# Attention scores by column: the causal mask added on DVE in PSUM, and three pairs of banks in turn

**Profile.** The page is one execution under the profiler, slowest core; times in us unless marked ns, Lnnn a source line. Parts: engine busy times, 40 slices in busy tenths (PEclk is TensorE's granted clock), DMA queues, the critical chain, the costliest instruction groups (busy, mean ns, idle before and its releaser), DMA issues. The chain is left out here.

```text
span 432.6 us, 8872 instructions; the slowest of 8 cores (419.6 to 432.6 us)
## 1 busy us (share of the span) xinstructions
PE 396.7 (92%) x3392; PEld 304.7 (70%) x3392; DVE 287.0 (66%) x862; ACT 216.3 (50%) x390; POOL 155.4 (36%) x182
## 2 busy tenths in 40 slices
PE   1799999999988999979999999999989989998974
PEld 0667774546677776547778888788878878887862
DVE  3546894243665884254778888878877877986741
ACT  1554224435651225741333756765665775666642
POOL 4400001001224100022425676665657665556430
PEclk9999997559995999998999999999999999999986
DMA  7993000000000000000000000000000000000000
GB/s 169 384 341 118 2 0 2 2 1 2 2 0 0 2 1 2 2 2 0 2 2 2 2 2 2 0 2 3 2 2 2 2 0 2 2 2 14 14 10 15
DMA packets 3770, 12.01 MB, mean 28 GB/s; under 512 B 272, under 2 KB 2576, under 8 KB 3472
## 3 DMA queue, kind: packets, MB, share of 16 engines
q1 hardware_dynamic: 3728, 11.44, 8.1%
HBM read 10.92 MB, written 0.52 MB: 26 GB/s over the span
## 5 line engine op out<-in xcount | busy, mean ns | idle before, releaser
L552 PE MATMUL ps<-s_ffn,hf 128*128 128x128 f32 x544 | 74.4, 282 | 4.5 <-DVE acc L1299 3.2
L552 PEld LDWEIGHTS ps<-s_ffn,hf 128*128 128x128 f32 x544 | 68.9, 196 | 11.4 <-issue 8.8
L1108 POOL TENSOR_TENSOR ln_v<-mv,s_start 128x2 f32<-128x2 f32 x40 | 7.8, 196 | 176.3 <-DVE mv L1224 175.3
L1155 POOL TENSOR_TENSOR rr<-rv,s_start 128x16 f32<-128x16 f32 x16 | 46.3, 2895 | 42.7 <-DVE rv L1479 42.7
L544 PE MATMUL ps<-xnT_high,up_high 128*128 128x512 f32 x88 | 47.8, 544 | 0.6 <-DVE acc L1299 0.6
L1464 DVE TENSOR_TENSOR Pr<-ps,s_attn 128x512 f32<-128x512 f32 x64 | 39.7, 683 | 8.3 <-PE ps L797 8.2
L915 ACT ACTIVATE hf<-ps 128x512 f32<-128x512 f32 x32 | 19.0, 599 | 47.9 <-PE ps L546 47.9
L935 ACT ACTIVATE Pr<-ps 128x768 f32<-128x768 f32 x32 | 25.6, 811 | 33.7 <-PE ps L636 33.4
L1035 ACT ACT_TABLE_LOAD x31 | 39.8, 1283 | 0.6
L546 PE MATMUL ps<-xnT_high,low_ffn 128*128 128x512 f32 x88 | 35.8, 406 | 0.0
L545 PE MATMUL ps<-xnT_low,up_high 128*128 128x512 f32 x88 | 35.7, 405 | 0.0
(11 more groups left out here) (147 smaller groups left out, 848.8 us busy)
## 6 DMA issues: line engine op xcount, KB each, us to landing
s_attn<-w_attn SPq DMA_DIRECT2D x1, 3402.0 KB, 20.7
s_ffn<-w_ffn SPq DMA_DIRECT2D x1, 2944.0 KB, 28.6
s_ffn<-w_ffn SPq DMA_DIRECT2D x2, 768.0 KB, 10.2
s_attn<-w_attn SPq DMA_DIRECT2D x1, 580.5 KB, 8.0
s_late<-w_late SPq DMA_DIRECT2D x1, 528.0 KB, 11.0
x_in<-x SPq DMA_DIRECT2D x2, 256.0 KB, 9.7
s_ffn<-w_ffn SPq DMA_DIRECT2D x2, 256.0 KB, 6.8
out<-R SPq DMA_DIRECT2D x4, 128.0 KB, 2.1
```

Source lines behind the costliest of these rows:

```text
L552: last = mm(dst[:, i * P:(i + 1) * P], lhs[j][:, k * P:(k + 1) * P], rhs_blocks[j], start=(j == 0), stop=(j == n - 1))
L1155: G.tensor_tensor(rr[:, :], rv[:, :], W["minus_half"][:, :], ALU.pow).then_inc(var_root, 1)
```

**Starting point.**

- time, median of 3 runs: 431.37 us (428.05 to 431.77)
- profiled execution, its own time: 434.38 us
- its span, slowest core (core 1): 432.6 us
- spans of cores 0 to 7: 420.5, 432.6, 419.6, 420.9, 425.5, 423.4, 421.4, 421.1 us
- mean granted PE clock, cores 0 to 7: 0.978, 0.939, 0.978, 0.975, 0.966, 0.979, 0.974, 0.978

**Task.**

```python
xn = _layernorm(x)
x = x + attn0(xn) + moe0(xn)        # attn0: 16 heads of 8, ALiBi bias, causal
xn = _layernorm(x)
x = x + retention_layers(xn) + moe1(xn)
# attn0
scores = jnp.einsum('bhtd,bhsd->bhts', q, k) * scale
scores = scores + bias[None]        # -slope * |t - s|, and -inf where s > t
attn = jax.nn.softmax(scores, axis=-1)
out = jnp.einsum('bhts,bhsd->bhtd', attn, v)
```

**Patch.** The two mask products of a column are taken out of PE's work. DVE adds the mask, now float32 and 256 wide, to the middle 256 elements of both banks in place, and ACT waits for that instead of for PE. The columns rotate over banks 0-1, 2-3 and 6-7; the rows stay as they were. One wait is added in add_ffn.

```diff
--- before.py
+++ after.py
@@ -38,8 +38,8 @@
     "start": ("ident", "gate0", "bias0", "iota", "eps", "minus_half"),
     "ffn0": ("experts0",),
     "fold": ("wvT1", "centre"),
-    "attn0": ("wk", "wq", "wv", "bias_q", "bias_k", "split_q", "split_k"),
-    "attn0_bf": ("pos", "pos_rows", "ident_bf", "mask_q", "mask_k"),
+    "attn0": ("wk", "wq", "wv", "bias_q", "bias_k", "split_q", "split_k", "mask_k"),
+    "attn0_bf": ("pos", "pos_rows", "ident_bf", "mask_q"),
     "late0": ("wo", "sum_rows", "spread"),
     "attn1": ("wqkvg", "ln_s", "ln_b", "gate1", "rope_own", "rope_other", "parity", "head_mask", "causal", "gn_s", "gn_b",
               "wo1", "w11", "w21"),
@@ -83,7 +83,7 @@
     c["ident"] = np.eye(P, dtype=f)
     c["ident_bf"] = bf16_bits(np.eye(P, dtype=f))
     later = np.where(p[None] > p[:, None], f(BIG), f(0))
-    c["mask_q"], c["mask_k"] = bf16_bits(later), bf16_bits(np.ascontiguousarray(later.T))
+    c["mask_q"], c["mask_k"] = bf16_bits(later), np.concatenate([later.T, later.T], 1)
 
     c["sum_rows"] = (p[:, None] == 32 * (np.arange(32)[None] % 4) + DH0).astype(f)
     c["spread"] = np.concatenate([(p[:, None] == 32 * q + p[None] // 32) for q in range(4)], 1).astype(f)
@@ -259,8 +259,8 @@
     for i, piece in enumerate(order):
         kind = piece[0]
         if kind in ("row", "col"):
-            where[piece] = [2 * turn, 2 * turn + 1]
-            turn = 1 - turn
+            where[piece] = [[0, 1], [2, 3], [6, 7]][turn]
+            turn = (turn + 1) % (2 if kind == "row" else 3)
         elif kind == "proj":
             where[piece] = [piece[2] % 4]
             turn = 0
@@ -404,7 +404,7 @@
         up_ps, hid_ready, down_ps, down_added = sem("up_ps"), sem("hid_ready"), sem("down_ps"), sem("down_added")
         kq0_ps, high_ready, split_ready, v_ps, v_ready = sem("kq0_ps"), sem("high_ready"), sem("split_ready"), sem("v_ps"), sem("v_ready")
         rows_ps, rows_max, max_wide, maxT_ps, q_shifted = sem("rows_ps"), sem("rows_max"), sem("max_wide"), sem("maxT_ps"), sem("q_shifted")
-        cols_ps, exp_ready, pv_ps, pv_copied = sem("cols_ps"), sem("exp_ready"), sem("pv_ps"), sem("pv_copied")
+        cols_ps, cols_masked, exp_ready, pv_ps, pv_copied = sem("cols_ps"), sem("cols_masked"), sem("exp_ready"), sem("pv_ps"), sem("pv_copied")
         sums_ps, sums_inv, spread_ps, o_ready, y0_ps, y0_added = (sem(n) for n in ("sums_ps", "sums_inv", "spread_ps", "o_ready", "y0_ps", "y0_added"))
 
         in_stats, in_root, xn_ready, xh0_ready = sem("in_stats"), sem("in_root"), sem("xn_ready"), sem("xh0_ready")
@@ -630,11 +630,8 @@
                     for j in range(2):
                         rows = slice(32 * (r0 + j), 32 * (r0 + j) + 32)
                         first = b * T + (1 - i) * P
-                        mm(banks[:, j, i * T:(i + 1) * T], Kg[rows, g, first:first + P], Qg[rows, g, half(b)], start=(i == 0), stop=False,
-                           skip_group_check=True)
-                for j in range(2):
-                    last = mm(banks[:, j, P:P + T].rearrange("p (k t) -> p k t", k=2), ident_bf, twice(W["mask_k"]), start=False, stop=True,
-                              skip_group_check=True)
+                        last = mm(banks[:, j, i * T:(i + 1) * T], Kg[rows, g, first:first + P], Qg[rows, g, half(b)], start=(i == 0), stop=(i == 1),
+                                  skip_group_check=True)
                 last.then_inc(cols_ps, 1)
 
             def pv(piece, p, G):
@@ -928,7 +925,7 @@
                 A(Vx[:, :, :, 0:DH0], bank[5].rearrange("p (k h d) -> p k h d", k=NT, h=H0), ACT.Copy).then_inc(v_ready, 1)
 
             def col(piece, p, n):
-                act.wait_ge(cols_ps, 16 * p + n + 1)
+                act.wait_ge(cols_masked, 16 * p + n + 1)
                 if 16 * p + n >= 4:
                     act.wait_ge(pv_ps, 8 * p + n // 2 - 1)
                 slot = 2 * (n % 4)
@@ -1323,6 +1320,11 @@
                 link(V.tensor_scalar(high, src, -1.0, None, ALU.mult))
                 V.scalar_tensor_tensor(rest, src, -1.0, high, ALU.mult, ALU.subtract).then_inc(max_wide, 1)
 
+            def mask_columns(piece, p, n):
+                dve.wait_ge(cols_ps, 16 * p + n + 1)
+                o = pair_banks(piece)[:, :, P:P + T]
+                V.tensor_tensor(o, o, W["mask_k"].unsqueeze(1).to_broadcast([P, 2, T]), ALU.add).then_inc(cols_masked, 1)
+
             def shift_queries(p, b, j):
                 dve.wait_ge(maxT_ps, 4 * p + 2 * b + j + 1)
                 q = Qg[:, 2 * j:2 * j + 2, half(b)]
@@ -1412,6 +1414,8 @@
                     split_rest(piece, *n)
                 elif kind == "row":
                     row_maxima(piece, *n)
+                elif kind == "col":
+                    mask_columns(piece, *n)
                 elif kind == "maxima":
                     maxima(*n)
                 elif kind == "turnmax":
@@ -1506,6 +1510,7 @@
             def add_ffn(m):
                 c = m % 4
                 if m >= HALVES - 4:
+                    dve.wait_ge(mid_ready, m + 1)
                     add_experts(c)
                 dve.wait_ge(w2_ps, m + 1)
                 V.tensor_tensor(flat(R[:, two(c)]), flat(R[:, two(c)]), bank[5][:, 0:T], ALU.add).then_inc(ffn_added, 1)
```

**Predicted.** PE was taken to bound the columns, at a low clock in pass 0 on the slowest core. The sum -8.6 + 3 - 3.4 + 2.5 = -6.5 us led from 431.4 to about 425 us, range 418 to 434 us.

**Outcome.** Slower: a run takes 1.5% more time than it did.

The changed kernel takes 436.68 us (median of 4 runs, 436.45 to 436.96), the kernel before 431.57 us beside it (428.05 to 435.21). The ratio is 1.0146, 95% interval 1.0086 to 1.0207: slower by about 1.5%. A ratio leaves out executions that took over 1.5% longer than the fastest of their kernel (here the 435.21 us) or in which one half of the chip ran longer at a lower clock. I had predicted 425 us and faster.

A forecast was written before the change was run, and what follows sets the result against it.

The forecast's parts named there:

- PE bounds the columns, the products are a cost there: Columns of both passes, slowest core: PE is busy 29.98 of 30 us in pass 0, nearly always in pass 1.
- 8.6 us for 16 pairs of products: Pass 0 columns at the low clock: removing 16 pairs of mask products, 0.54 us each, saves 8.6 us.
- ACT sets the pace at the full clock and limits the gain of pass 1 to 3.4 us: Pass 1 columns: ACT needs 1.87 us per two columns against PE's 2.30 us, so about 0.43 us is gained eight times.
- The mask costs 0.68 us on DVE: Columns: one 128x512 mask out of PSUM takes 0.68 us, 1.36 us for two columns, below PE and ACT in throughput.
- The exposed part of the link: Masks on DVE between PE and ACT: estimated exposed cost of 3 us in pass 0 and 2.5 us in pass 1.
- DVE's order: DVE works in order: waiting statistics, expert weights and reciprocals hold up masks and exponentials; pass 0 has more such work.
- The gain comes from the core whose clock is low: The gain comes mostly from the time-setting core, slowed in pass 0; full-clock cores gain little, perhaps nothing.
- the strongest way to the other side: Waits on DVE idle PE, the low clock spreads and reaches pass 1, about 436 us; slower by over 1%: 0.24.

**Why the prediction was wrong.**

Predicted was 425 us with a range of 418 to 434 us; the kernel took 436.68 us, a ratio of 1.0146 (1.0086 to 1.0207) to the kernel before. The main cause: the mask on DVE stands between PE and ACT, so that PE runs out of free banks and waits within the columns. At the full clock this used up what the removed products gave, and with the waiting and the lost products together PE's granted clock fell to half in the columns of pass 0 on all eight cores, for 23.9 to 30.7 us, where before it had on one (27.3 us) and in part on another (6.8 us). At the start of pass 0 PE was busy for 2.23 us of 4, before for 3.81 us, and the median core's span went from 421.3 to 432.4 us. The runs separate the parts:

- The banks are not it: with three pairs of banks and the masks left on PE the ratio was 0.9972 (0.9914 to 1.0029).
- The removed products are worth little: with no mask on any engine, 0.9947 (0.9894 to 1.0000), and 3.3 us in the columns of pass 1 (23.0 to 19.7 us).
- The link costs as much as the products at the full clock. In the changed kernel the twelfth column of pass 1 started 12.1 us after the first on a core at the full clock; the kernel before needed 12.3 us, and with no mask at all it was 9.5 us. The whole of pass 1 at the full clock comes to 23.7 us, an estimate from the stretches in which two cores had it, against 23.2 us before and 19.7 us with no mask. With the masks both on PE and on DVE, a core took 33.1 us for the columns of pass 0 against 27.7 us, 3.7 us of the difference before its clock fell, and 24.9 against 23.0 us for pass 1.
- The clock comes on top. Before the change one core had 27.3 us at half the clock in pass 0 and took 37.4 us where six others at the full clock took 27.3 us: 10 us for one fall. After it pass 1 took 25.7 to 29.4 us with 6.8 to 20.5 us at half the clock, 2.0 to 5.7 us above the estimate of 23.7 us. Half the clock took 23.9 to 30.7 us of pass 0 in the changed kernel, 3.4 to 17.1 us with PE's products kept beside DVE's, and 3.4 to 13.7 us with no mask and no link. The link and the lost products each contribute; neither alone brings falls of such length. How the loss in pass 0 divides between waiting and clock is not shown, as no core ran the changed kernel's pass 0 at the full clock.

"TensorE: Matmul & The Clock Gate" of the Trainium skill (section on a second failure mode) describes a kernel in which PE idles briefly between groups as it cycles through PSUM banks, so that the clock goes to and fro. This trace agrees in kind: the longest idle stretch of PE in the columns of pass 0 was 1.61 us, it ended when ACT freed a pair of banks, and on the slowest core the products that started 0.7 us later ran at half the clock. Here the clock did not go to and fro in pass 0, though, but stayed low for 23.9 us on that core.

Point by point:

- PE bounds the columns, the products are a cost there: right for the kernel before. At half the clock I took 8.6 us for 16 pairs of products. That was somewhat too much: on the core that I read it from, only 11 of the 16 pairs started while the clock was low, and at the full clock the next products start 0.32 us after a pair, not 0.54 us, which makes 7.5 us. The slowest core did go from 37.4 to 34.1 us in pass 0, at a low clock in both: the whole term, link included, came to -3.3 us where I had -8.6 + 3 = -5.6 us.
- ACT sets the pace at the full clock and limits the gain of pass 1 to 3.4 us: right as to the mechanism and size. With no mask at all the gain was 3.3 us, with the exponentials back to back.
- The mask costs 0.68 us on DVE: right, 0.69 us.
- The exposed part of the link is 3 us in pass 0 and 2.5 us in pass 1, by a guess: this term was too small. In pass 1 it was 4.0 us at the full clock (the 23.7 us of the estimate against 19.7 us with no mask), so that the gain of 3.3 us was used up without any fall of the clock. In pass 0, with PE's products kept, it was 3.7 us up to the fourteenth column and 5.4 us in all, with 3.4 us at half the clock.
- I named DVE's order, masks queued behind statistics and reciprocals, as what exposes it, more in pass 0. With the masks on both engines and at the full clock the fourteenth column came 3.7 us late in pass 0 and 0.9 us in pass 1, where DVE has less of this work: that speaks for it. But taking the masks ahead of those pieces made the kernel slower, 1.0250 (1.0152 to 1.0347). There the pieces that were put off kept PE waiting in their turn, 1.4 us for the divided outputs; what the rest of that loss was is open. Shortening the mask to four elements in all brought the ratio to 0.9959 (0.9921 to 0.9996). So the mask's own length counts too, although DVE had the time for it.
- The gain comes from the core whose clock is low: this step failed, and it decided the sign. The sum took the pattern of falls as given, low in pass 0 on one core and full in pass 1, and put the clock that the change could lose at nothing. On the slowest core after, pass 1 had 20.5 us at half the clock and took 29.4 us instead of 23.3 us, which undid the 3.3 us of pass 0 and more. I had written this down as the strongest way to the other side, with 436 us, and it is what came, but gave slower only 0.24.

What stays open: why one core of the kernel before fell in pass 0 although it was as busy there as the others (3.81 us of the first 4), and how the changed kernel's pass 0 would run if its clock were held, which no run brought about.

**What to carry to other kernels.**

Before moving work off a full PE onto another engine that feeds a third, ask what PE does while the first result passes along the new chain: with three pairs of banks it sat idle for 1.6 us early in pass 0 and for 1.8 us early in pass 1. Compare the engines' throughput, and also how long one result takes through the chain and what it queues behind. PE relieved of work can lose clock when it waits in short stretches, and in the kernel before one long fall (10 us) cost more than all the products that were removed give in a pass at the full clock (3.3 us, and no more since ACT was next in line). Look at the clock of every core before: if some cores fall in some executions, as here, the others may be near it. That last point is a suspicion that these runs fit and do not prove.

**What the runs showed of the hardware.**

- The clock fell on all eight cores early in the columns of pass 0, where the slowest core's longest idle stretch was 1.61 us and its PE was busy for 2.23 us of the first 4. It stayed at half for 23.9 to 30.7 us, although the slowest core's PE was busy for 28.2 of the 34.1 us of those columns.
- In the kernel before, one core's clock fell 2.3 us into the columns of pass 0 and stayed low for 27.3 us, with PE busy for 3.81 of the first 4 us and for 37.2 of 37.4 us in all. Six cores that were as busy in the first 4 us kept the full clock there.
- Ten unused bf16 products of 128x256, put where PE would idle, took 1.26 us and delayed the next column not at all; two before each of the next six columns and those ten shortened the low clock by some 12 us per core in pass 0.
- An addition in PSUM of 4 elements per partition took 0.16 us and one of 512 took 0.69 us; as a link between PE and ACT even the short one cost 1.9 us over the 16 columns of pass 1.
